# Causal masks of row maxima added in PSUM by VectorE, activation tables requested early, a new order of calls, head 0 without transfers

**Profiler page.** The page is one execution under the profiler, slowest core; times in us unless marked ns, Lnnn a source line. Parts: engine busy times, 40 slices in busy tenths (PEclk is TensorE's granted clock), DMA queues, the critical chain, the costliest instruction groups (busy, mean ns, idle before and its releaser), DMA issues. The chain is left out here.

```text
span 1572.8 us, 29162 instructions
## 1 busy us (share of the span) xinstructions
PE 1441.3 (92%) x10194; PEld 1109.0 (71%) x10194; DVE 1181.4 (75%) x3237; ACT 995.3 (63%) x2307; POOL 367.7 (23%) x474
## 2 busy tenths in 40 slices
PE   4899999999999999999999999999788999999896
PEld 3577877778777787777777777777455666666663
DVE  4577777777777777777878777776787888888875
ACT  2366666666666666666666666666355877778573
POOL 2022222221122111222222222223222332222211
PEclk8899999999999999999999999999987999999998
DMA  6021111211112111121111121220300000100100
GB/s 172 14 51 32 28 28 29 43 39 28 28 31 48 32 28 28 31 44 35 28 28 28 38 45 28 58 48 1 91 21 11 21 21 21 25 18 21 28 12 20
DMA packets 41147, 54.36 MB, mean 35 GB/s; under 512 B 11774, under 2 KB 23978, under 8 KB 41002
## 3 DMA queue, kind: packets, MB, share of 16 engines
q1 hardware_dynamic: 41002, 52.51, 15.0%
HBM read 9.89 MB, written 1.05 MB: 7 GB/s over the span
## 5 line engine op out<-in xcount | busy, mean ns | idle before, releaser
L1098 ACT ACTIVATE t<-PS 128x512 f32<-128x512 f32 (+3 forms) x384 | 188.9, 492 | 148.4 <-PE PS L661 94.5
L1544 DVE TENSOR_REDUCE t<-PS 128x1 f32<-128x512 f32 (+3 forms) x384 | 210.7, 550 | 77.3 <-PE PS L634 54.4
L1561 DVE TENSOR_TENSOR t<-t 128x512 fp32r<-128x512 f32 (+3 forms) x384 | 211.5, 551 | 9.6 <-ACT t L1099 9.4
L1099 ACT ACTIVATE t<-PS 128x512 fp32r<-128x512 f32 (+3 forms) x384 | 188.6, 491 | 0.0
L713 PE MATMUL PS<-t 128*128 128x512 f32 (+3 forms) x384 | 150.1, 391 | 21.9 <-ACT t L1132 21.6
L632 PE MATMUL PS<-t 128*128 128x512 f32 (+3 forms) x384 | 140.8, 391 | 24.8 <-DMA t<-t 13.0
L1248 ACT ACTIVATE t<-PS,t 128x128 f32<-128x128 f32 x256 | 113.2, 463 | 67.7 <-DVE t L1804 67.7
L660 PE MATMUL PS<-t 128*128 128x512 f32 (+3 forms) x384 | 149.0, 388 | 2.7 <-DMA t<-t 2.2
L1408 POOL TENSOR_TENSOR t<-t 128x16 f32<-128x16 f32 x32 | 92.8, 2900 | 234.1 <-DVE t L1666 234.1
L678 PE MATMUL PS<-t 128*66 128x512 f32 (+3 forms) x384 | 138.8, 361 | 0.0
L661 PE MATMUL PS<-t 65*128 65x512 f32 (+3 forms) x384 | 133.7, 348 | 0.0
(11 more groups left out here) (189 smaller groups left out, 3872.5 us busy)
## 6 DMA issues: line engine op xcount, KB each, us to landing
t<-t SPq DMA_DIRECT2D x188, 128.0 KB, 2.3
t<-t SPq DMA_DIRECT2D x64, 256.0 KB, 3.4
t<-in_c_rot SPq DMA_DIRECT2D x4, 512.0 KB, 5.6
t<-in_L_ffn_wqkv SPq DMA_DIRECT2D x2, 768.0 KB, 7.6
t<-in_L_attn_Wv SPq DMA_DIRECT2D x2, 512.0 KB, 7.4
out<-t SPq DMA_DIRECT2D x4, 256.0 KB, 2.3
t<-in_L_ffn_w SPq DMA_DIRECT2D x2, 341.0 KB
t<-in_L_attn_x SPq DMA_DIRECT2D x2, 256.0 KB, 3.2
```

What stands on the lines that cost most here:

```text
L1098: e.activation(Es[:, k % NS, 0:n], b[:, 0:n], ACT.Exp).then_inc(a_es.up((t, k)), 1)
L1099: e.activation(Eh[:, o:o + n], b[:, 0:n], ACT.Exp).then_inc(a_eh.up((t, k)), 1)
L1544: e.tensor_reduce(n[:, c, ib:ib + 1], bank(k % 2)[:, 0:hi - lo], AX.X, ALU.max, negate=True).then_inc(d_max.up((t, k)), 1)
L1561: e.tensor_tensor(El[:, o:o + n], Es[:, k % NS, 0:n], f32(Eh[:, o:o + n]), ALU.subtract).then_inc(d_el.up((t, k)), 1)
```

**Old kernel.**

| quantity | value |
|---|---|
| median of three executions | 1573.04 us (1572.93 to 1578.7) |
| profiled execution | 1574.63 us, span 1572.8 us |
| TensorE (PE) busy | 1441.3 us, 92% |
| weight loads (PEld) busy | 1109.0 us, 71% |
| VectorE (DVE) busy | 1181.4 us, 75% |
| ScalarE (ACT) busy | 995.3 us, 63% |
| GpSimd (POOL) busy | 367.7 us, 23% |
| mask matmuls of the maxima (line 634) | 256, 59.8 us, mean 234 ns |
| maxima on VectorE (line 1544) | 384, 210.7 us, mean 550 ns |
| idle time of TensorE ahead of the maxima (line 632) | 24.8 us, of which 13.0 us for a DMA |

**Task.**

```python
xn = layer_norm(x, gamma_in)
q, k, v = heads(xn @ Wq) * scale, heads(xn @ Wk), heads(xn @ Wv)
sim = jnp.einsum('bhid,bhjd->bhij', q, k)
sim = jnp.where(causal_mask, -jnp.finfo(sim.dtype).max, sim)
attn = jax.nn.softmax(sim, axis=-1)
out = jnp.einsum('bhij,bhjd->bhid', attn, v)
adj = jnp.clip(attn.reshape(b * HEADS, n, n) + jnp.eye(n), 0.0, 1.0)
deg = jnp.sum(adj, axis=-1, keepdims=True)
feats = v.reshape(b * HEADS, n, DHEAD)
for l in range(2):
    h = feats @ gnn_w[l] + gnn_b[l]
    h = jnp.einsum('bij,bjd->bid', adj, h) / deg
    feats = jax.nn.gelu(h + feats, approximate=False)
out = out + (feats @ lin_w + lin_b).reshape(b, HEADS, n, DHEAD)
return layer_norm(merge_heads(out) @ Wo, gamma_out)
```

**Change tried.** In the maxima, the mask matmul is gone, and VectorE adds the mask to 128 columns of the PSUM bank (`causal`) before it reduces the bank. `exp_table` and `gelu_table` run a one-column activation that asks for a table. Head 0 gets its operands from projection weights that hold K (or Q) twice, so that both halves of the partitions are filled by matmul and copied by `head0`, without `part` and `double`; these now begin at head 1. Several input loads are issued later or in another order, and the preparation of the value weights (`widen_v`) is a call of its own. In the loop, the calls of TensorE, VectorE, ScalarE and GpSimd stand in another order.

```diff
         def tensor(e):
+            def head0(c):
+                q.wait_ge(*d_turn[c])
+                q.wait_ge(*w_wd[0])
+                sl = slice(c * 512, (c + 1) * 512)
+                for i in range(2):
+                    b = bank(2 + 2 * i + c)
+                    e.matmul(b, twins[:, i, 0, :], xh[:, sl], start=True, stop=False)
+                    e.matmul(b, twins[:, i, 1, :], xh[:, sl], start=False, stop=False)
+                    m = e.matmul(b, twins[:, i, 0, :], xl[:, sl], start=False, stop=True)
+                m.then_inc(p_proj.up((0, c)), 1)
...
             def smax(t, k):
-                diag = c == ib // 4
-                m = e.matmul(bank(b)[:, 0:hi - lo], Q1[r][:, ib * P:(ib + 1) * P], K1[r][:, lo:hi], start=True, stop=not diag)
-                if diag:
-                    m = e.matmul(bank(b)[:, hi - lo - P:hi - lo], identB[:], cmB[:, 0, :], start=False, stop=True)
-                m.then_inc(p_max.up((t, k)), 1)
+                e.matmul(bank(b)[:, 0:hi - lo], Q1[r][:, ib * P:(ib + 1) * P], K1[r][:, lo:hi], start=True,
+                         stop=True).then_inc(p_max.up((t, k)), 1)
...
             turn(0, 0)
             turn(1, 1)
-            values()
-            for c in range(2):
-                proj(0, c, 2 + c)
-            for c in range(2):
-                proj(1, c, 4 + c)
-            for c in range(2):
-                projv(0, c)
-            for k in range(NTL):
+            head0(0)
+            head0(1)
+            values(0)
+            values(1)
+            proj(1, 0, 4)
+            proj(1, 1, 5)
+            smax(0, 0)
+            smax(0, 1)
+            mixed(0)
+            mixed(1)
+            smax(0, 2)
+            smax(0, 3)
+            projv(0, 0)
+            projv(0, 1)
+            for k in range(4, NTL):
                 smax(0, k)
...
                 graph2(t - 1, 9)
+                graph2(t - 1, 6)
                 scores(t, 1)
-                graph2(t - 1, 6)
+                graph2(t - 1, 8)
+                smax(t + 1, 0)
+                graph2(t - 1, 10)
+                smax(t + 1, 1)
                 scores(t, 2)
-                smax(t + 1, 0)
-                smax(t + 1, 1)
-                scores(t, 3)
                 tailT(t - 2, 0)
...
+                smax(t + 1, 8)
                 scores(t, 9)
                 scores(t, 10)
+                smax(t + 1, 9)
+                graph1(t, 0)
+                scores(t, 11)
+                proj(t + 2, 0, 2)
                 av(t, 6)
-                graph1(t, 0)
-                graph2(t - 1, 11)
-                smax(t + 1, 11)
-                scores(t, 11)
-                smax(t + 1, 10)
                 av(t, 9)
-                proj(t + 2, 0, 2)
+                av(t, 7)
+                proj(t + 2, 1, 3)
                 graph2b(t - 1)
                 if t == NH:
                     qkv(0)
-                proj(t + 2, 1, 3)
-                av(t, 7)
                 av(t, 8)
+                smax(t + 1, 11)
                 av(t, 10)
                 av(t, 11)
                 graph2(t, 0)
+                smax(t + 1, 10)
+                graph2(t, 2)
                 graph1(t, 1)
-                graph2(t, 2)
+                graph2(t, 1)
                 mrow(t + 1)
...
         def scalar(e):
+            def exp_table(t):
+                if t >= NH:
+                    return
+                q.wait_ge(*w_half[0])
+                e.activation(fsc[:, 0:1], half[:, 0:1], ACT.Exp)
+
+            def gelu_table(t):
+                if t >= NH:
+                    return
+                e.activation(fsc[:, 0:1], half[:, 0:1], ACT.Gelu)
...
+                exp_table(t)
                 scores(t, 0)
...
+                scores(t, 11)
+                proj(t + 2, 0, 2)
                 hopend(t - 1, 1)
-                if t == 0:
-                    linear(4, 6)
-                scores(t, 11)
                 feats(t, 0)
-                proj(t + 2, 0, 2)
+                gelu_table(t)
                 share(t, 0)
...
         def vector(e):
+            def causal(t, k):
+                if t >= NH:
+                    return
+                ib, c = UNITS[k]
+                o = ib % 4 * P
+                q.wait_ge(ld["cm"], 16)
+                q.wait_ge(*p_max[t, k])
+                s = bank(k % 2)[:, o:o + P]
+                e.tensor_tensor(s, s, cm[:, 0, :], ALU.add).then_inc(d_cm.up((t, k)), 1)
+
             def smax(t, k):
                 lo, hi = c * 512, min((ib + 1) * P, (c + 1) * 512)
+                if c == ib // 4:
+                    q.wait_ge(*d_cm[t, k])
...
                 smax(t + 1, 0)
                 scores(t, 1)
+                scores(t, 2)
+                scores(t, 3)
+                causal(t + 1, 1)
+                causal(t + 1, 2)
                 smax(t + 1, 1)
                 if t == 0:
                     linear(0, 7)
                 smax(t + 1, 2)
-                scores(t, 2)
-                scores(t, 3)
                 tail(t - 2, 0)
+                share(t - 1, 1)
+                causal(t + 1, 3)
                 smax(t + 1, 3)
```

More of the change, by code:

```diff
@@ L169, in program @@
         El = sb1([P, EC], F32R)
+        twins = El[:, 0:512].rearrange("p (i s d) -> p i s d", i=2, s=2)
         NS = 3
@@ L247, in program @@
         maxes = [(t, k) for t in heads for k in (range(NTL) if t == 0 else (0, 1, 2, 3, 4, 5, 6, 7, 8, 9, 11, 10))]
+        maskings = [(t, k) for t, k in maxes if UNITS[k][1] == UNITS[k][0] // 4]
         hops = [(t, k) for t in heads for k in (0, 2, 1, 3, 4, 5, 7, 9, 6, 8, 10, 11)]
@@ L274, in program @@
         a_lin = signal("a_lin", range(1, 5))
-        a_hi = signal("a_hi", halves)
+        a_hi = signal("a_hi", halves[2:])
+        a_k0 = signal("a_k0", range(2))
+        a_q0 = signal("a_q0", range(2))
         a_v = signal("a_v", halves)
@@ L293, in program @@
         d_max = signal("d_max", maxes)
+        d_cm = signal("d_cm", maskings)
         d_nm = signal("d_nm", heads)
@@ L372, in apart @@
         def apart(t, c):
-            return s_apart[c], 32 * (t + 1)
+            return s_apart[c], 32 * t
         def twice(t):
-            return s_twice, 32 * (t + 1)
+            return s_twice, 32 * t
         def row_ready(t):
@@ L412, in sync @@
             e.dma_start(x0[:, 0:4, :], x_tiles[:, 0:4, :]).then_inc(ld["xa"], 16)
+            e.dma_start(gam_in[:], I["L0_attn_gamma_in"].rearrange("(d a) -> d a", a=1)).then_inc(ld["gin"], 16)
             e.dma_start(x0[:, 4:8, :], x_tiles[:, 4:8, :]).then_inc(ld["xb"], 16)
@@ L416, in sync @@
             e.dma_start(WkD[:], I["L0_attn_Wk"].rearrange("f (h d) -> f h d", h=HA)).then_inc(ld["wk"], 16)
-            e.dma_start(gam_in[:], I["L0_attn_gamma_in"].rearrange("(d a) -> d a", a=1)).then_inc(ld["gin"], 16)
             e.dma_start(Wv, I["L0_attn_Wv"]).then_inc(ld["wv"], 16)
@@ L423, in sync @@
             e.dma_start(cm[:], I["c_causal"].rearrange("a p d -> p a d")).then_inc(ld["cm"], 16)
[L424 to L432, removed]
             for t in range(2):
                 e.dma_start(gb[:, t, :], I["L0_attn_gnn_b"][t:t + 1, :].broadcast_to([P, DH])).then_inc(ld["gb"], 16)
[L435 to L439, removed]
             def part(t):
@@ L486, in weights @@
                         e.dma_start(b1[l][0:n, 3 * f + c:3 * f + c + 1], src).then_inc(w, 16)
-            part(0)
-            double(0)
-            for t in range(NH):
+            part(1)
+            double(1)
+            q.wait_ge(*d_zero["WG"])
+            e.dma_start(WG[:, 0:DH], I["c_ident"][0:66, 0:DH]).then_inc(ld["wg"], 16)
+            e.dma_start(WG[0:DH, DH:P], I["L0_attn_gnn_w"][0]).then_inc(ld["wg"], 16)
+            e.dma_start(WG[:, P:130], I["c_ident"][0:66, 64:66]).then_inc(ld["wg"], 16)
+            for t in range(2):
+                e.dma_start(WW1[t * DH:(t + 1) * DH, :], I["L0_attn_gnn_w"][1]).then_inc(ld["ww1"], 16)
+            e.dma_start(WO[0:DH, :, :], I["L0_attn_Wo"].rearrange("(h e) n -> e h n", h=HA)).then_inc(ld["wo"], 16)
+            e.dma_start(linw[:], I["L0_attn_lin_w"]).then_inc(ld["lw"], 16)
+            e.dma_start(linb[:], I["L0_attn_lin_b"].rearrange("(d a) -> d a", a=1)).then_inc(ld["lb"], 16)
+            e.dma_start(x0[:, 8:16, :], x_tiles[:, 8:16, :]).then_inc(ld["xc"], 16)
+            mrow(0)
+            for t in range(1, NH):
                 if t + 1 < NH:
@@ L495, in sync @@
                     double(t + 1)
+                if t == 4:
+                    e.dma_start(wqkv0, I["L0_ffn_wqkv"][0]).then_inc(ld["wqkv0"], 16)
+                    e.dma_start(bandF, I["c_band"].rearrange("s p n -> p s n")).then_inc(ld["band"], 16)
+                    e.dma_start(shm, I["c_shift"].rearrange("s p n -> p s n")).then_inc(ld["shm"], 16)
+                    e.dma_start(gam_out[:], I["L0_attn_gamma_out"].rearrange("(a d) -> a d", a=1).broadcast_to([P, DM])).then_inc(ld["gout"], 16)
                 if t == NH - 3:
@@ L545, in turn, with values, mixed @@
```

(157 more changed lines are left out.)

**Forecast.** The prediction took TensorE to set the pace, busy 845 of 880 us in the heads. Masks 28, banks -6, order 10 and start 10 summed to 42 us gained, so 1531 us, range 1505 to 1560 us.

**After the run.** Run time went down by 1.3%.

| | before | after |
|---|---|---|
| median | 1572.99 us | 1553.65 us (1548.76 to 1563.68) |
| ratio, 95% interval | 1 | 0.9867 (0.9832 to 0.9903) |
| profiled execution, span | 1574.63, 1572.8 us | 1548.79, 1547.0 us |
| first scores of head 0 begin | 47.65 us | 37.55 us |
| one head, mean of heads 4 to 30 | 32.90 us | 32.54 us |

The kernel became faster by 1.3%, 19 us. The profiled execution is one of the two fastest of four, which have mean granted clocks of 0.966 to 0.978. The length of a head is the distance between the transpositions of the row maxima (`mrow`) of head 4 and head 30, 1034.86 - 179.43 us before and 1013.01 - 167.04 us after, over 26; idle is the sum of the idle times ahead of TensorE's matmuls there, issuing the rest.

A forecast was written before the change was run, and what follows sets the result against it.

The forecast's parts named there:

- still below TensorE: In the heads, the mask additions lift VectorE from 77% to about 83% busy, which leaves TensorE the busier engine.
- Masks off TensorE: In the maxima, 256 mask matmuls at about 0.11 us each no longer issue on TensorE: 28 us gained.
- Masks on VectorE: Ahead of the masked reductions, 256 additions of 128 columns at about 0.28 us each: 72 us more on VectorE.
- Two banks for the maxima: Each masked maximum takes longer to free its bank, of which there are two: 6 us lost.
- the strongest to the other side: In the two-bank ring, each addition stalls TensorE its whole 0.28 us: 72 us against 48, 1597 us; slower had chance 0.07.
- Order of calls: In the loop over heads, the new order hides some of TensorE's 35 us of idleness: 10 us gained.
- The sum: Over the whole kernel, 28 - 6 + 10 + 10 = 42 us gained, so 1531 us.
- Start: At head 0, duplicated weights let the maxima begin near 22 instead of 34.88 us: 10 us gained after some give-back.
- Tables: Inside the heads, tables brought in early count as nothing, since loads are already taken ahead of the waits.

**Why the prediction was right in its direction and twice too large in its size.**

The main cause of the outcome: the gain of 1.3% (19 us) comes from the new start and the new order of calls, while moving the masks to VectorE brought nothing. With the masks as matmuls on TensorE again, and all else as changed, the kernel took 1544.4 us, a ratio of 0.9833 (0.9772 to 0.9893), against 0.9867 (0.9832 to 0.9903) with the masks on VectorE. What the masks' move freed on TensorE came back as waits, above all one of 0.63 us a head ahead of the first matmul of `graph2` (the second layer's product with the attention matrix), 19.6 us in all: it waits for VectorE's `graph2b`, and the kernel before has no such wait.

The step that failed is the price of the masks on VectorE. The prediction took VectorE, at 83%, as still below TensorE, let 6 us be lost in the two banks, and so counted 22 us net for the masks. Measured between the kernels that differ in the masks alone, the move frees 15 us of issuing on TensorE and brings 28 us of idle time. Both are worked out from the heads of the profiled executions; by the ratios the two kernels are 5 us apart, well within their intervals.

- **Masks off TensorE, forecast 28 us.** The mechanism holds, the size does not. In heads 4 to 30 TensorE issues 31.19 us a head with the masks and 30.72 without them, all else as changed: 0.47 us, 15 us over 32 heads. Against the kernel before (31.58 us) it is 0.86 us, 27.5 us over 32 heads, which fits the forecast by luck: 0.40 of the 0.86 us came with the new order. The 0.11 us that the prediction put on a mask were read at one place: 0.04 us for the mask itself and 0.07 us because the call behind it took 0.31 instead of 0.24 us, which a call behind narrow matmuls takes without a mask too (712.65 to 712.96 us in the kernel before). Over a head a mask cost 0.06 us.
- **Masks on VectorE, forecast 72 us and a busy share of 83%, no loss outside the banks.** They took 71.9 us, 292 ns each, and the share in the stretch from 120 to 1000 us is 84% (737 of 880 us). These figures are right, but the step from "still below TensorE" to "no loss" is the one that failed: TensorE's idle time is 0.95 us a head with the masks on TensorE and 1.82 us with them on VectorE, 28 us over 32 heads.
- **Two banks for the maxima, forecast 6 us lost.** Wrong in place. In the new order TensorE's wait for the reductions in the banks is 5.0 us, less than the 10.1 us before the change. In the old order, the masks moved alone made the kernel 2.4% slower, with this wait growing from 10.1 to 43.5 us: the way that the prediction had named as the strongest to the other side.
- **Order of calls, forecast 10 us gained.** Too low. With the masks on TensorE, the new order and the early table requests took the ratio from 0.9945 (the new start alone) to 0.9833, some 18 us; in the profiled executions a head became 0.82 us shorter, 26 us over 32 heads. Which of the moved calls did it is open.
- **The sum.** Forecast 28 - 6 + 10 + 10 = 42 us. The terms measured on profiled executions are 15 - 28 + 26 + 10 = 23 us, against 19 us between the medians. That the direction came out right owes to the order and the start, not to the masks on which the prediction rested.
- **Where the new wait comes from.** VectorE now calls `feats`, which makes the low part of the graph features, ahead of `graph2b`, which scales the second layer's result and so frees bank 5 for TensorE. The additions make VectorE late, so that `feats` starts 0.08 us after a GpSimd addition of 1.28 us, and its first half lasts 1.48 us, where it takes 0.42 us alone and took 0.84 us before the change; `graph2b` stands behind it. Four runs bear on this. With that GpSimd addition held back until `graph2b` is done, and nothing else changed, `feats` took 0.41 us, the wait fell to 0.2 us and the kernel took 1532.8 us, ratio 0.9737 (0.9689 to 0.9785). With the two VectorE calls exchanged the wait went too, and the ratio was 0.9796 (0.9742 to 0.9849). Without the mask additions, in the same order, `feats` started first in 22 of 31 heads, the wait fell to 3.6 us and the ratio was 0.9669 (0.9598 to 0.9741). With the masks on TensorE it was 1.2 us. So the order and VectorE's additions were both needed; neither alone makes the wait.
- **Start, forecast 10 us.** Right. The first scores begin at 37.55 instead of 47.65 us, and the start alone gave 8.7 us (ratio 0.9945, 0.9924 to 0.9966).
- **Tables, forecast nothing in the heads.** The traces agree: 78 table loads of 1,283 ns before and after, and the idle time of `graph2` behind ScalarE's copy is 21.6 us in both.

Of the 25.8 us between the two profiled spans, 10.1 lie ahead of the first scores and 9.9 between the row maxima of head 0 and of head 31 (1021.26 before, 1011.40 after). The other 6 lie behind the last maxima, where the granted clock falls at different places in the two executions; no part of the change was shown to make them.

That the masks' move pays once GpSimd is out of the way (0.9833 with the masks on TensorE, 0.9737 with them on VectorE and the GpSimd addition later) compares kernels that differ in two places; the later addition with the masks on TensorE was not tried.

**What to carry to other kernels.**

Work moved from the busiest engine to one with room can come back as waits of the busiest engine: here 15 us were freed and 28 us of idle time came. The busy share of the receiving engine did not show that; its order of calls around each release of the busiest engine did. A count that fits its forecast can still be the sum of two parts: of 0.86 us a head less issuing, the masks made 0.47. Where a kernel's change has several parts, time each alone: here one part was worth 9 us, one some 18 us, and one cost 39 us alone and returned nothing with the others. And when an instruction gets longer though its work is the same, look at what ran beside it on the other engines.

**What the hardware showed that was not expected.**

A VectorE instruction with two SBUF inputs and a GpSimd addition in SBUF did not share the time: whichever came second bore the cost. `feats`, 128x256, took 0.41 us with no GpSimd instruction beside it and 1.48 us when it began 0.08 us after GpSimd's 1.28 us, which kept its length. When it began first, by 0.1 us or less, it took 0.42 us, and GpSimd's instruction 1.47 to 1.56 us. `graph2b`, with one input in PSUM, took 0.69 us beside the same GpSimd addition when it was called first, and 0.69 us without. The Trainium skill, in "GPSIMD Engine Reference", section 1 (Specifications), lists GpSimd's SBUF interfaces as shared with VectorE, with contention for VectorE instructions that have two SBUF inputs; the traces agree, and add that here less than a tenth of a microsecond between the two starts decided who waits.
